# A state-space scan interleaved with attention: units of one state scanned in pairs

**Profile.** The page is one execution under the profiler, slowest core; times in us unless marked ns, Lnnn a source line. Parts: engine busy times, 40 slices in busy tenths (PEclk is TensorE's granted clock), DMA queues, the critical chain, the costliest instruction groups (busy, mean ns, idle before and its releaser), DMA issues. The chain is left out here.

```text
span 2795.9 us, 28366 instructions
## 1 busy us (share of the span) xinstructions
PE 2257.2 (81%) x9928; PEld 1007.7 (36%) x9928; DVE 1867.0 (67%) x2565; ACT 1301.7 (47%) x2221; POOL 1220.0 (44%) x596
## 2 busy tenths in 40 slices
PE   3566665789978888789978888689978898799989
PEld 1221112345533223345434223344444222355544
DVE  5678876798874655798884663798894672644431
ACT  5445554455542454454443354455553355244431
POOL 2677862896642011696563011397671201211121
PEclk7777777999988999899988999799988899899989
DMA  5675512322214112232215012222215002121111
GB/s 195 182 224 186 192 43 80 119 70 84 91 51 83 43 30 67 102 100 72 82 45 115 32 20 80 84 94 83 81 67 109 37 13 57 69 91 61 61 57 60
DMA packets 74365, 238.47 MB, mean 85 GB/s; under 512 B 10912, under 2 KB 27808, under 8 KB 55024
## 3 DMA queue, kind: packets, MB, share of 16 engines
q1 hardware_dynamic: 48880, 152.76, 18.0%
q10 hardware_dynamic: 25344, 83.90, 9.3%
HBM read 190.35 MB, written 41.68 MB: 83 GB/s over the span
## 5 line engine op out<-in xcount | busy, mean ns | idle before, releaser
L2108 DVE TENSOR_REDUCE nm<-PS 128x1 f32<-128x512 f32 x512 | 333.2, 682 | 206.8 <-PE PS L1012 205.4
L1607 POOL TENSOR_TENSOR ys<-ys,region 128x1024 f32<-128x1024 f32 x128 | 346.5, 2707 | 150.4 <-DVE region L1821 150.4
L416 PE MATMUL PS<-ht,pair 128*128 128x512 bf16 x768 | 303.7, 395 | 120.6 <-PEq L433 56.1
L1618 POOL TENSOR_TENSOR region<-region 128x1024 f32<-128x1024 f32 x128 | 366.4, 2864 | 70.9 <-DMA region<-xd_d 54.1
L1497 ACT ACTIVATE region<-PS 128x1024 f32<-128x1024 f32 x256 | 258.2, 1022 | 240.1 <-PE PS L1023 235.2
L1817 DVE TENSOR_TENSOR_SCAN region<-region 128x1024 f32<-128x1024 f32 x96 | 329.7, 3434 | 13.7 <-ACT region L1248 10.9
L1658 POOL TENSOR_TENSOR region<-region 128x512 f32<-128x512 f32 x128 | 203.0, 1595 | 249.1 <-DVE region L1843 244.0
L417 PE MATMUL PS<-ht,pair 128*128 128x512 bf16 x768 | 303.2, 395 | 0.0
L418 PE MATMUL PS<-ht,pair 128*128 128x512 bf16 x768 | 302.5, 394 | 0.0
L1012 PE MATMUL PS<-region 96*128 96x512 bf16 x512 | 216.3, 430 | 83.6 <-DVE nm L2108 81.1
L1023 PE MATMUL PS<-region 99*128 99x512 bf16 x512 | 206.7, 425 | 38.7 <-ACT region L1497 36.9
(11 more groups left out here) (225 smaller groups left out, 4199.7 us busy)
## 6 DMA issues: line engine op xcount, KB each, us to landing
pair<-pair_d SPq DMA_DIRECT2D x96, 1024.0 KB, 5.2
region<-xd_d ACTq DMA_DIRECT2D x128, 256.0 KB, 3.4
pair<-chunks ACTq DMA_DIRECT2D x24, 1024.0 KB, 7.5
pair_d<-pair ACTq DMA_DIRECT2D x24, 1024.0 KB, 4.8
region<-stk_d SPq DMA_DIRECT2D x120, 128.0 KB, 5.8
stk_d<-region SPq DMA_DIRECT2D x20, 384.0 KB, 3.0
xt<-x SPq DMA_DIRECT2D x4, 1024.0 KB, 6.1
x_d<-xt SPq DMA_DIRECT2D x4, 1024.0 KB, 4.4
```

The source lines that it names most:

```text
L416: nc.tensor.matmul(dst, l(0), r(0), start=start, stop=False)
L1607: nc.gpsimd.tensor_tensor(y, y, mem.bx[:, i % 2], ALU.add).then_inc(s_["y_acc"], 1)
L1618: nc.gpsimd.tensor_tensor(mem.bx[:, i % 2], mem.du[:, NE * u:NE * (u + 1)], mem.bb[:, s % 2].unsqueeze(1).to_broadcast([P, NE, S]), ALU.mu ...
L2108: nc.vector.tensor_reduce(nm1[:, c % 2, i:i + 1], src, AX.X, ALU.max, negate=True).then_inc(*Af.one())
```

**Timings so far.**

| | before |
|---|---|
| median of 3 runs | 2800.01 us (2799.1 to 2802.06) |
| the profiled execution, its span | 2797.71 us, 2795.9 us |
| busy in 150 to 400 us, of each 50: PE | 32.90, 36.98, 30.94, 31.23, 34.24 us |
| DVE | 35.21, 39.71, 44.08, 42.12, 42.07 us |
| ACT | 23.45, 29.00, 27.94, 26.05, 26.98 us |
| POOL | 34.98, 34.34, 41.67, 41.60, 40.22 us |
| granted TensorE clock there | 0.73, 0.80, 0.71, 0.70, 0.70 |
| first cast of the row maxima (line 2083), steps 8, 16, 24, 32 | 215.44, 266.47, 322.15, 383.27 us |

**Computes.**

```python
x = x + attn(layernorm(x))                      # 32 heads of 16, 8 groups, softmax, no mask
x = x + ssm(ctx, z=layernorm(x))                # below
x = x + ffn(layernorm(x))                       # 16 heads of 128 with rope, then 4 experts
# ssm: 512 channels, 16 states
def step(state, xs):
    d_t, B_t, C_t, u_t = xs
    dA = exp(d_t[..., None] * A)
    state = state * dA + (d_t * u_t)[..., None] * B_t[:, None, :]
    y_t = einsum('ben,bn->be', state, C_t)      # sum over the 16 states
```

**Modification.** Steps 0, 3, 6, ..., 30 of the attention each take both units of one state (5 to 15), the other steps none. Before, the 22 units were spread one at a time over steps 1 to 35 (step j ends at (j + 1) * 22 // 36 of them). With QC = 4, FIRST_EARLY is 10, NU is 2 and DS is 16.

```diff
 FIRST_EARLY = 2 * (QC + 1)
 SCAN_FIRST = [[_n] for _n in range(FIRST_EARLY)]
-_n = FIRST_EARLY
-for _j in range(JCOLS + NCOLS):
-    _k = FIRST_EARLY + min(NUNIT - FIRST_EARLY, (_j + 1) * (NUNIT - FIRST_EARLY) // 36)
-    SCAN_FIRST.append(list(range(_n, _k)))
-    _n = _k
+_at = {3 * _i: QC + 1 + _i for _i in range(DS - QC - 1)}
+SCAN_FIRST += [list(range(NU * _at[_j], NU * (_at[_j] + 1))) if _j in _at else [] for _j in range(JCOLS + NCOLS)]
+_n = NUNIT
 assert _n == NUNIT
```

**After the run.** The kernel now needs 0.67% more time.

The changed kernel took 2819.24 us (median of 4 runs, 2815.47 to 2819.91), the kernel before 2799.56 us (2797.21 to 2802.06): a ratio of 1.0067, 95% interval 1.005 to 1.0085, about 20 us slower. The profiled execution (2815.47 us, the shortest of the four) has a span of 2813.7 us against 2795.9 us, and the whole difference of 17.8 us arises in the first stage. The next stage's VectorE work begins at 513.93 us, before at 496.01 us.

A forecast was written before the change was run, and what follows sets the result against it. VectorE and TensorE were taken as nearly level in steps 0 to 31, waiting for each other through two row banks. Pairs +13, one unit more +2, step 0 -4 and tail -3 gave +8 us: 2808 us, range 2792 to 2824.

The forecast's parts named there:

- Main cause: Attention steps 0 to 31: TensorE, with two row banks, can't cover two scan units at once; VectorE has nothing stored up afterwards.
- Cost of a pair: Attention steps with two units: about 2 us more for each of ten pairs, less about 0.7 us each, +13 us.
- TensorE's lead of some 3.5 us: TensorE runs about two rows ahead, nearly hiding single units of 4.1 us but leaving 4.7 us of an 8.2 us pair uncovered.
- The 0.7 us of shorter scans: The first scan of each pair on VectorE meets an idle GpSimd, saving about 0.7 us a pair.
- One unit more between steps 2 and 31: Attention steps 2 to 31 hold one scan unit more than before, +2 us.
- Step 0 takes two units for free: Attention step 0: two units go into a time when VectorE waited 7.86 us for TensorE, -4 us.
- The tail gives back 3 us: After step 30: four units leave the tail, but TensorE's column scores set the pace there, so only -3 us.
- The opposite case: Pairs cost only their work, step 0 and tail give back about 10 us: 2790 us; any faster result had chance 0.24.

**Why the prediction was right, and where its sum was off.**

The forecast was 2808 us, slower, with a range of 2792 to 2824 us; 2819 us was measured. The direction (given a chance of 0.51) and the range held, and so, in the main, did the mechanism. The sum of +8 us was less than half of what was measured (+20 us), and its terms missed to both sides. In the profiled spans the steps in the middle were forecast at +13 + 2 = +15 us and measured at +19.3 us; step 0 and the tail were forecast at -7 us and measured at -1.4 us. That the time fell inside the range owes something to the width of the range.

**Main cause: right.** The prediction said that TensorE, with two banks for rows, can't cover two scan units at once and that VectorE has nothing stored up afterwards. With the units at the same pace, but one in each of two neighbouring steps, the kernel took 2797.5 us instead of 2819.2 us (before: 2799.0 us beside it); with pairs at the old pace it took 2822.2 us. Putting both units of a state into one step is the whole loss. The traces show how: TensorE waits for a row bank during each pair, up to 9.07 us, then VectorE waits for the rows of the steps without a unit, in all 33.3 us between the casts of the row maxima in steps 8 and 32 against 15.4 us with single units. With the units prepared one at a time and only VectorE's scans in pairs it waited 30.8 us, at nearly the busy time of single units (147.3 against 146.7 us), and the kernel took 2811.9 us.

**Cost of a pair: mis-sized.** "About 2 us more for each of ten pairs, less about 0.7 us each" made +13 us. Between those casts eight pairs cost 20.0 us more than the same units singly, 2.5 us each; the pairs of steps 3 and 6, ahead of the first column scores, cost nothing. Three things were wrong in it. TensorE's lead of some 3.5 us, which was to leave 4.7 us of a pair uncovered, wasn't there: its wait in the eight pairs was 6.48 to 9.07 us, 7.6 us on average, and beside 16 single units, of which each was to leave 0.6 us, it still waited 49.2 us in all. The 0.7 us of shorter scans didn't come: the scan's mean there was 2958 ns, with single units 2982 ns, before 2965 ns. The first scans of the eight pairs were to meet an idle GpSimd, but only one did; they took 2.28 to 4.23 us, 3.09 us on average, the second ones 2.83 us. The Trainium skill (SBUF — State Buffer, "SBUF: two separate sides") says that VectorE instructions with two SBUF inputs and GpSimd instructions that read SBUF share a port pair, which whoever starts first holds for the whole instruction. The trace agrees: from step 0 to the cast of step 32 the changed kernel's scans beside work of GpSimd took 2.28 to 4.23 us, those with none beside them 2.28 us. And ScalarE was left out: its four decays in a row, 2.54 us, hold back exponentials. With the decays in two halves the kernel took 2813.8 us instead of 2819.2 us, but the intervals of the two overlap.

**One unit more between steps 2 and 31, +2 us: nothing.** The count was off (steps 2 to 31 hold 18 units before and 20 after), and more units in that stretch didn't cost time by themselves: with single units the stretch between the casts held 16 units in 167.1 us, before 15 in 167.8 us.

**Step 0 takes two units for free, -4 us: wrong, and the largest miss.** VectorE's wait of 7.86 us for TensorE behind the row maxima of step 0 did fill up, but the cast of step 8, with six units done instead of four, came 6.7 us later, with pairs and with single units alike (+6.6 us). In TensorE's program the splitting of weights stands behind the row scores that now waited for VectorE: its last split matmul of step 0 started at 177.29 us, before at 173.91 us. Of the 8.4 us or so that two units take, about 1.7 us was hidden.

**The tail gives back 3 us: too little.** From the cast of step 32 to the next stage the time fell from 112.7 to 104.7 us, with three units fewer. The terms of the profiled spans then are 6.7 + 19.3 - 8.1 = 17.9 us.

**The opposite case** was that VectorE's work sets these steps and bunching is free, 2790 us. Against it stands VectorE's idle time between the casts: 23.8 us before, 20.3 us with single units, 37.5 us after.

What stays open is how the loss divides between VectorE's pair and its preparation in pairs. Scanning in pairs with the preparation apart took 2811.9 us, preparing in pairs with the scans a step apart 2813.4 us; each brings some 15 us over 2797.5 us, together they bring 22 us, so the two shares don't simply add up. The second variant also made GpSimd wait 21.6 us for products and ScalarE 21.6 us for GpSimd, and its share can't be taken for the preparation's own. The intervals of both overlap with that of the changed kernel, so how much each falls short of it isn't settled; that all three are slower than single units is.

**What to carry to other kernels.**

Where one engine does long side work between short steps of a pipeline with shallow buffers, compare the side work of one step with what the other engine can do ahead, here two rows: beside units of 4.2 us one at a time VectorE waited 15.4 us for rows and beside the same units in pairs 33.3 us, and the total of busy time hardly shows it. Spread such units over steps; here two short pieces of the main work between them, which free two buffers, didn't help (2824.8 us). And a schedule that bunches one engine's work can bunch its suppliers' as well, so look at what stands in line behind them. A wait to be filled is a gain only if nothing stands behind it in the other engine's program: here two units put into a wait of 7.86 us hid only about 1.7 us.

**What the runs showed that was not expected.**

Two row maxima between the two units of a pair brought nothing, and by the medians it was worse than no gap: 2824.8 against 2819.2 us, with 6.7 us more busy time of VectorE between the casts of steps 8 and 32. Three small instructions that split the row maxima (a cast, a subtraction, a cast, 32x128 elements) take 0.2 to 0.3 us each at their shortest. In this variant all three of one step took 2.0 to 2.1 us (348.96 to 355.2 us), while GpSimd worked without a break from 346.74 to 355.17 us; over the three splits between the casts they came to 16.6 us, in the changed kernel to 9.8 us. That GpSimd is what made them long was seen in the traces and not tried by itself.

```profile
348.96 2.08 DVE L2086 CAST region<-region 32x128 bf16<-32x128 f32 x1
351.07 2.11 DVE L2088 TENSOR_TENSOR region<-region 32x128 f32<-32x128 f32 x1
353.22 2.03 DVE L2091 CAST region<-region 32x128 bf16<-32x128 f32 x1
```

The waits for row scores and the time don't always go together: with the units prepared in pairs and scanned a step apart VectorE waited 21.2 us for row scores, nearly as before (20.1 us), and the kernel was still 14 us slower. Part of that is busy time of VectorE, 152.1 us between the casts against 146.7 us with single units, and part the waits of GpSimd and ScalarE told above.
